# Routed attention on Trainium2: token 8p+t on partition p, x loaded in two pieces, the last two steps of Wq and Wk in one load each

## What was changed

Token 8p+t, instead of 128t+p, stands on partition p in tile t, for x, the residual and the output; a partition's tokens are then adjacent in memory. x is loaded in two pieces (tiles 0 to 3, with rows of 8 KB, and tiles 4 to 7) instead of five. Wq and Wk of steps 2 and 3 are loaded with one load each, with rows of 4 KB, where row 256+2p+k' stands on partition p in step 2+k'; both loads stand ahead of x, where those of step 3 stood behind tiles 0 and 1. The waits follow.

```diff
-    x_tiles = x.rearrange("(t p) d -> p t d", p=P)
-    out_tiles = out.rearrange("(t p) d -> p t d", p=P)
+    x_tiles = x.rearrange("(p t) d -> p t d", p=P)
+    out_tiles = out.rearrange("(p t) d -> p t d", p=P)
...
-        x_loaded = [sem(f"x_loaded{i}") for i in range(TH + 1)]
+        x_loaded = [sem(f"x_loaded{i}") for i in range(2)]
...
             def load_qk(k):
                 feat = slice(k * P, (k + 1) * P)
+                if k == 2:
+                    rest = slice(k * P, KC * P)
+                    sp.dma_start(wq_raw[:, k:KC, :], Wq[rest, :].rearrange("(p k) d -> p k d", p=P)).then_inc(wq_loaded[k], 16)
+                    sp.dma_start(wk_raw[:, k:KC, :], Wk[rest, :].rearrange("(p k) d -> p k d", p=P)).then_inc(wk_loaded[k], 16)
+                    return
                 if k == 0:
...
             load_qk(0)
             load_qk(1)
             load_qk(2)
-            load_x(0, slice(0, 1))
-            load_x(1, slice(1, 2))
-            load_qk(3)
-            load_x(2, slice(2, 3))
-            load_x(3, slice(3, 4))
+            load_x(0, slice(0, TH))
             for c in range(HC):
                 sp.dma_start(w1g_raw[:, c], W1g_in[c]).then_inc(w1g_loaded[c], 16)
             sp.dma_start(bcol[:], hidden_bias).then_inc(bias_loaded, 16)
-            load_x(TH, slice(TH, NT))
+            load_x(1, slice(TH, NT))
...
             def qk_hi_parts(k):
-                act.wait_ge(wq_loaded[k], 16)
+                act.wait_ge(wq_loaded[min(k, 2)], 16)
                 split_hi(wq[0][:, k, :], wq_raw[:, k, :], qk_hi)
-                act.wait_ge(wk_loaded[k], 16)
+                act.wait_ge(wk_loaded[min(k, 2)], 16)
                 split_hi(wk[0][:, k, :], wk_raw[:, k, :], qk_hi)
...
                 for t in range(a, b):
-                    dve.wait_ge(x_loaded[min(t, TH)], 16)
+                    dve.wait_ge(x_loaded[t // TH], 16)
                     dve.bn_stats(st[:, t, :], xn[:, t, :]).then_inc(stats_done, 1)
```

## What the kernel has to compute

```python
def reference(x, Wq, Wk, Wv, W1, b1, W2, b2, Wg1, bg1, Wg2, bg2, expert_scales, expert_biases):
    xn = _layernorm(x, axis=-1)
    q = einsum('btd,od->bto', xn, Wq)
    k = einsum('btd,od->bto', xn, Wk)
    v = einsum('btd,od->bto', xn, Wv)
    scores = einsum('bqd,bkd->bqk', q, k)
    s = einsum('bqk,bkd->bqd', softmax(scores * inv_sqrt_d), v)
    flat = xn.reshape(-1, 512)
    r = relu(flat @ W1 + b1) @ W2 + b2
    r = r * sigmoid(tanh(flat @ Wg1 + bg1) @ Wg2 + bg2)
    top = argmax(softmax(r))
    f = flat * expert_scales[top] + expert_biases[top]
    return x + s * silu(f)
```

## Baseline

| | |
|---|---|
| time, median of 3 | 189.49 us (189.27 to 213.62) |
| time of the profiled execution | 189.23 us |
| its span, slowest core (5) | 187.4 us |
| spans of the cores | 186.1 to 187.4 us |
| granted TensorE clock | 0.999 to 1.000 on every core |
| busy | PE 179.1 us (96%), PEld 147.1, DVE 118.2, ACT 68.8, POOL 51.7 |
| chain that ended last | PE 86%, DVE 5%, DMA 4% |
| loads of 256 KB, issue to landing (median) | xn 8.3 us, wq_raw 6.6 us, wk_raw 6.8 us |

### Profiler output for the unedited kernel

How to read it: one execution, slowest core, us unless ns; L and a number is a source line. 1 busy time by engine, 2 the same in 40 slices (tenths; PEclk the granted TensorE clock), 3 DMA queues, 4 the chain that set the end, 5 groups by cost and what they waited for, 6 DMA issues and landing times.

```text
span 187.4 us, 2173 instructions; the slowest of 8 cores (186.1 to 187.4 us)
## 1 busy us (share of the span) xinstructions
PE 179.1 (96%) x828; PEld 147.1 (79%) x828; DVE 118.2 (63%) x218; ACT 68.8 (37%) x116; POOL 51.7 (28%) x43
## 2 busy tenths in 40 slices
PE   6697899999999999999999999999999999999993
PEld 6474587888888888888887888888888888888892
DVE  2468798267221456527876888999542999951251
ACT  4335654334153321223433766754220595000000
POOL 1275743093000000261420356510000199300000
PEclk9999999999999999999999999999999999999999
DMA  6898910000000000049991000391000101021111
GB/s 171 210 322 263 322 66 0 0 0 0 3 0 2 0 0 0 3 186 181 218 250 60 3 0 0 70 321 56 5 0 0 56 0 58 3 112 56 56 56 56
DMA packets 7466, 14.84 MB, mean 79 GB/s; under 512 B 1440, under 2 KB 1952, under 8 KB 7328
## 3 DMA queue, kind: packets, MB, share of 16 engines
q1 hardware_dynamic: 6160, 10.25, 17.4%
q0 software_dynamic: 1152, 4.19, 9.0%
q10 hardware_dynamic: 144, 0.26, 0.4%
HBM read 12.61 MB, written 2.10 MB: 78 GB/s over the span
## 4 chain that ended last, share of the span: by engine, by line
PE 86%; DVE 5%; DMA 4%; SPq 1%; POOL 1%; issue 0%
PE ps L719 58%; PE ps L830 23%; DMA xn<-x 4%; PE ps L790 2%; DVE xn L481 2%; DVE st L470 1%; DVE xnT_lo L459 1%; POOL rstd L303 1%; PE ps L731 1%; PE ps L805 1%; SPq L240 1%; PE ps L798 0%; PE ps L812 0%; SPq L239 0%; DVE xn L612 0%
## 5 line engine op out<-in xcount | busy, mean ns | idle before, releaser
L830 PE MATMUL ps<-V_hi,PT_hi 128*128 128x512 f32 (+1 forms) x72 | 26.6, 370 | 0.0
L830 PE MATMUL ps<-V_hi,PT_lo 128*128 128x512 f32 (+1 forms) x72 | 26.4, 366 | 0.0
L830 PE MATMUL ps<-V_lo,PT_hi 128*128 128x512 f32 (+1 forms) x72 | 26.3, 366 | 0.0
L719 PE MATMUL ps<-yT_hi,xnT_hi 128*128 128x512 f32 x64 | 25.0, 391 | 0.0
L719 PE MATMUL ps<-yT_hi,xnT_lo 128*128 128x512 f32 x64 | 24.9, 389 | 0.0
L719 PE MATMUL ps<-yT_lo,xnT_hi 128*128 128x512 f32 x64 | 24.9, 389 | 0.0
L343 POOL TENSOR_TENSOR total<-total,st_keys 128x512 f32<-128x512 f32 x12 | 18.4, 1533 | 8.5 <-ACT st_keys L406 7.6
L330 POOL DMA_INDIRECT rows<-expert_table,expert x8 | 8.6, 1080 | 43.4 <-DVE expert L555 34.6
L391 ACT ACTIVATE st_keys<-ps 128x512 f32<-128x512 f32 x16 | 9.6, 600 | 26.3 <-PE ps L719 26.3
L459 DVE TENSOR_TENSOR PT_lo<-st_keys,PT_hi 128x512 fp32r<-128x512 f32 x16 | 18.7, 1184 | 0.0
L612 DVE SCALAR_TENSOR_TENSOR xn<-ps,rden,xn 128x512 f32<-128x512 f32 (+1 forms) x9 | 6.2, 688 | 14.6 <-PE ps L830 14.6
(11 more groups left out here) (105 smaller groups left out, 354.2 us busy)
## 6 DMA issues: line engine op xcount, KB each, us to landing
xres<-x SPq DMA_DIRECT2D x1, 2048.0 KB, 11.2
out<-xres SPq DMA_DIRECT2D x7, 256.0 KB, 2.0
xn<-x SPq DMA_DIRECT2D x4, 256.0 KB, 8.3
w1g_raw<-W1g SPq DMA_DIRECT2D x4, 256.0 KB, 8.6
xn<-x SPq DMA_DIRECT2D x1, 1024.0 KB, 11.4
wv_raw<-WvT SPq DMA_DIRECT2D x1, 1024.0 KB, 11.2
wq_raw<-Wq SPq DMA_DIRECT2D x3, 256.0 KB, 6.6
wk_raw<-Wk SPq DMA_DIRECT2D x3, 256.0 KB, 6.8
```

The source lines that it names most:

```text
L719: mm = pe.matmul(dst, stat(a, k), mov(m, k), start=(k == 0 and s == 0), stop=(k == KC - 1 and s == 2))
L830: mm = pe.matmul(dst, PT[n][a][:, c, first:first + P], V[m][:, c, cols], start=(c == 0 and s == 0), stop=(c == NT - 1 and s == 2))
```

## Forecast, written ahead of the run

The prediction took a chain through x, not TensorE, to bound the opening. Between x landing 3.6 us later (193.1 us) and a faster-load case (190.3), it took 2.6 us later, all else kept: 192.1 us, range 190.3 to 193.8.

## Timing with the edit

Run time went up by 2.3%.

| | before | after |
|---|---|---|
| time, median | 189.38 us | 194.02 us (193.36 to 194.33) |
| ratio, 95% interval | | 1.0226 (1.0187 to 1.0264) |
| span, slowest core | 187.4 us (core 5) | 192.1 us (core 4) |
| granted TensorE clock, by core | 0.999 to 1.000 | 0.981 to 1.000 |
| packets on SyncE's queue | 6160 | 4160 |

The change made the kernel slower, by 4.6 us in the medians and 2.3% in the ratio, which leaves out one execution of the kernel before, of 213.62 us, that ran in a slower state. The interval begins at 1.0187, so the slowdown is clear, but that it is over 2% is not.

What follows compares the result with a forecast made beforehand.

Steps and rivals of the forecast that it cites:

- The step that x, not TensorE, bounds the opening, and that the rest passes whole: Opening: a chain through x bounds it until the first dense product at 22.65 us; its loss or gain reaches the end whole.
- The step that x would land at 15.4 us at the rates of before: Loads of x: 3.15 MB moved at about 13.7 us, seen 1.7 us later; landing 3.6 us later than tile 0, 193.1 us.
- The count of bytes: Loads up to tiles 0 to 3 of x: twelve of 0.262 MB, 3.15 MB, moved by about 13.7 us at the rates of before.
- The step that longer rows would take 1.0 us off that: Loads of x: longer rows may lift the slow start of 185 GB/s; a point between, 2.6 us later than before, 192.1 us.
- The low end of the estimate: Loads at 363 GB/s from 3 us on, 0.3 MB moved by then: x lands at about 12.6 us, time 190.3 us.
- The step that the chain behind the landing keeps its 10.84 us: From landing of tile 0 to first dense product: 10.84 us of VectorE, GpSimd and turning work, from which the change takes nothing.
- The step that a fallen clock is the unlikely way to over 2%: TensorE stands still some 3 us before the turning, clock falls, products run at half speed: 194.5 us; over 2% slower, chance 0.14.
- The step that stores and residual are off the path: Stores and the residual's load: they keep their bytes and are off the path.

## Looking back

### Why the prediction had the direction right and the size too small

The measured outcome: 4.6 us slower, ratio 1.0226 (1.0187 to 1.0264). The forecast was 192.1 us, 2.6 more than before, with a range up to 193.8, and 84% for a change within 2%. The median of 194.02 lies just past the range; the interval holds 2%, so on which side of it the change lies stays open. What the sum lacked is 0.7 us in the landing of x and 1.1 us of a fallen clock.

**The main cause.** The first half of x is needed first, and it now stands behind 0.52 MB more of weights and counts as landed only when all its four tiles (1.05 MB instead of 0.26) have landed. On the slowest core its statistics start at 15.13 us instead of 11.81. That is 3.3 of the 4.4 us by which the first dense product is late. The other 1.1 us goes with TensorE's clock, which fell to half during the wait: the slowest core, with a mean granted clock of 0.981, needed 11.93 us from statistics to first dense product, and two cores of the same execution with 1.000 needed 10.74. With only the order changed, in the kernel before, the time was 191.60 us; with order and grouping it was 194.71 (ratio 1.0283, 1.0227 to 1.0340) against 189.29, and with the long rows on top 194.02 (all medians). With the loads of Wq and Wk of step 3 put back behind x, and x still in one load, it was 191.75. So the order has about 2.3 us, the grouping about 3.1 on top of it, and the long rows may have given 0.7 back. Each of these shares holds what the clock cost in its run.

**The step that x, not TensorE, bounds the opening, and that the rest passes whole: right, but for TensorE at half speed on the slowest core.** From the first dense product to the last addition of the residual it is 162.22 us before and 162.45 after, so the rest added 0.2.

**The step that x would land at 15.4 us at the rates of before: right within 0.5 us.** The count of bytes had no long rows in it, so its test is the kernel with the new order and grouping but rows of 2 KB: the statistics started at 14.77 to 15.87 us, 15.4 in the mean of the cores, and at 15.87 on the slowest. In the changed kernel they started at 15.13 on the slowest core and at 14.52 to 15.07 on the others. The Trainium skill, "DMA: Bandwidth & Descriptors", in the section on why a DMA increments its semaphore by 16, says that only the full count of 16 means that all data has landed. The trace agrees: the load ended at 15.11 us, and VectorE, after a wait of 3.88 us, started on the first tile at 15.13.

**The step that longer rows would take 1.0 us off that: too much.** With this term the forecast had x land 2.6 us later than before; 3.3 were measured. The low end of the estimate came from the 363 GB/s of one window used as a rate for the whole load, but with rows of 4 and 8 KB the slowest core showed 210 GB/s over the first 10 us (185 before) and 289 and 324 in the next two windows of 2 us (344 and 363 before). By 14 us that is 3.33 MB instead of 3.26. With all rows short the slowest core's statistics started 0.74 us later and the kernel took 0.7 us more, which is within the intervals, and part of it is that this core moved 212 GB/s from 10 to 12 us where its neighbour moved 299.

**The step that the chain behind the landing keeps its 10.84 us: right on cores whose clock stayed up, wrong on the slowest.** It was 10.74 us on the two cores with clock 1.000, and 11.93 us on the core with 0.981. This is the larger miss: 1.1 us that the sum had at nothing, as it left the clock to an alternative beside it. A fall that lasts to about 22 us hides almost wholly beneath VectorE's chain: the cores at 0.991 needed 10.81 to 10.96. On the slowest core, where half speed still held from 22 to 24 us, the chain ran through TensorE. In each of four executions one core or two had a clock of 0.981 or 0.982, and the metric is the slowest core.

**The step that a fallen clock is the unlikely way to over 2%: the mechanism came, as named, and its price of 194.5 us was near.** It had a chance of 14%. In the kernel before TensorE had no wait above 1.5 us to judge it by; the change made one of 4.06 us, and the clock fell on six of eight cores. With seven products that nobody reads put into that gap it fell on two, and the time was 193.25 us (ratio 1.0192, 1.0142 to 1.0242), which points the same way, within the intervals. The direction of the forecast would have held without the clock; the nearness of 194.5 us needed both the later landing and the clock.

**The step that stores and residual are off the path: right.** With the layout alone changed 162.41 us lie between first dense product and last addition. But the layout alone was not free: 190.45 us, ratio 1.0043 (1.0015 to 1.0071), as x came to some cores later than to others (first statistics at 10.05 to 12.60 us, before at 10.14 to 11.81). Nothing in the prediction spoke of that.

**What stays open.** Why neighbouring cores share the bandwidth so unevenly when tiles with 16 KB between their 2 KB rows are loaded one by one was not tried. In one window of 2 us it was 120 and 367 GB/s on two neighbours, and 309 and 322 with one load of 8 KB rows. Nor was a wait of TensorE filled completely, so the whole price of the clock in the time of the kernel is not shown by a run, only by the cores' rows. Separate loads of x in the new layout, behind all of Wq and Wk, took 193.29 us, hardly less than the one load, since the late core of each pair had x at 14.0 to 14.8 us.

### What to carry to other kernels

Ask first which bytes must be there for the chain to start, and how many stand ahead of them on the queue; merging loads moves that point to the end of the merged load, and here five loads of 0.262 MB more ahead of that point cost 3.3 us. Take no credit for longer rows from the best window of a trace: here they gave some 0.7 us, and that was not clear of the noise. A wait that is made longer on TensorE can cost twice, since the clock may fall, and with eight cores the metric takes the core on which it stays low longest.

### What the runs showed of the hardware that was not expected

- Neighbouring cores compete unevenly in some load patterns. With tiles of x in separate loads (2 KB rows, 16 KB apart) their statistics started at 11.49 and 14.81 us on cores 2 and 3, and 10.05 to 12.60 us over all cores with only the layout changed.
- A fallen clock can be free. In the changed kernel six cores fell to half speed, five of them for 3 to 4 us, and these five started the dense products at most 0.22 us later, measured from their statistics, than a core that did not. With the loads of Wq and Wk of step 3 behind x it fell on five cores, and all eight needed 10.75 to 10.83 us.
- The length of the wait alone did not tell whether the clock fell. With the seven extra products it fell on two cores, behind gaps of 2.36 and 2.49 us, and stayed up on two others with gaps of 2.41 and 2.48. In the changed kernel it stayed up behind 2.39 and 3.48 us and fell behind 3.75 to 4.07.
